# Eight heads of attention weighed in one go: two bursts of products behind each other, and twelve probability buffers

## The chip, the core and the metric

One NeuronCore of a Trainium2 chip runs the whole program in one launch. The metric is device time in microseconds (us), the median of several executions. The engines named below are PE (TensorE; its weight loads are shown apart as PEld), ACT (ScalarE), DVE (VectorE), POOL (GpSimd) and SP (the queue that issues most DMAs). Each engine works through its own list in the order in which it was written; the engines meet only at semaphores.

## What is computed

A transformer layer on `x` of 4 batches x 256 tokens x 128 features. Cut to what matters here:

```python
h = x @ (sum_g cond[b, g] * weight[g] * mask).T + bias        # conditioned input
Q, K, V = split_heads(h @ Wq, h @ Wk, h @ Wv)                 # 16 heads of 8
scores = einsum('bhqd,bhkd->bhqk', rope(Q), rope(K)) / sqrt(8)
attn = softmax(where(causal, scores, -inf))
x = x + einsum('bhqk,bhkd->bhqd', attn, V).reshape(B, S, D) @ Wo
y = top-2 mixture of gated MLPs of x, plus a shared one       # 3 x (128 -> 512 -> 128)
x = x + int8-quantized linear layer of y
```

## The kernel before

The four batches are worked one after the other, `b` = 0 to 3. Each has two phases that overlap a little at their borders.

**Attention (`phase2`, line 254).** For each of 16 heads PE writes transposed scores into one of three PSUM banks (`score`, line 914: a mask product at line 930 and two products at lines 931 and 933), ACT takes their exponential into a buffer `probs` (`softmax`, line 459, instruction at line 463), and PE multiplies the probabilities by the values, four heads at a time (`weigh`, line 936, products at line 948). One `weigh` is a burst of 16 weight loads and 16 matmuls, each on a quarter of the array's columns, so that the four heads lie side by side; it fills one of two banks, `OT_BANK[j % 2]`. DVE copies that bank to `oT_raw` (`raw`, line 657), PE transposes it into the one bank `OTOK` (`group_transpose`, line 954), and DVE divides by the sums into `o_tok` (`normalize`, line 662). A group transpose waits until the group before it has been normalized, as there is only one `OTOK`.

A score of head h from the fourth on waits for the exponential of head h - 3, whose bank it takes. `softmax` of head number m over all batches waits until the products that last read its buffer are done (line 462).

**Order within the phase.** `phase2` yields the steps; PE and DVE both follow it, each taking the steps that concern it. In the list below sN is the score of head N, pvJ the products of the J-th four heads, otrJ the transposes of that group (on DVE: the normalization), earlyN a block of scores in the other orientation for the next batch (`fill`), from which DVE takes row maxima (`row_max`, line 636), qtr the transposes of the quantized rows of the batch before, and ffn its output product. For batches 1 and 2, before the change:

```
s0..s6 pv0 s7 qtr s8 otr0 s9 s10 pv1 s11 ffn s12 otr1 s13 s14 pv2 s15 early0
otr2 early1 pv3 early2 otr3 early3
```

Batch 0 has no qtr and ffn, but one step `wq` (the quantized weight) after otr1, and DVE works out that weight ahead of its first `raw` (`quantized_weight`, line 582). Batch 3 has no early steps. On DVE the step pv3 is followed at once by the maxima of the next batch's first block (line 775), qtr is a copy (line 706) behind the long `quantize` (line 684), and ffn is `finish` (line 710).

After the list PE runs `project` (line 965): it transposes `o_tok` (line 974) once the last group is normalized, and multiplies by Wo (line 982), from which DVE makes the input of the second phase.

**Mixture (`unit`, line 832).** Twelve units of gate, up and down products; PE, ACT and DVE pass them on to each other, and the next batch's remaining score blocks and maxima lie in between. The maxima go back through PE, ACT and a DMA into `qst` before the next batch's first score.

Of the kernel before, what the change touches and what calls it, by code (L numbers as in the profile page):

```python
# [27 lines left out]
ACT = mybir.ActivationFunctionType  # L28
# [3 lines left out]
H, DK = 16, 8  # L32
# [15 lines left out]
FILLS = 4 + 8  # L48
DMAS = 2 * len(K_PARTS)
ONES_BF = float(np.array(0x3F803F80, np.uint32).view(np.float32))  # L50
PSLOTS = 8
GROUP = 4
PV_LAG = 3
AHEAD = 2
# [3 lines left out]
FIRST_ORDER = (0, 1, 4, 5, 6, 7, 2, 3, 8, 9, 10, 11)  # L58
EARLY = 7
HELD = 4  # L60
EARLY_AT = (H - 1, H + 1, H + 2, H + 4)

MAXIMA = ((4,), (5, 6), (7,), (8, 9), (10,), (11,))
# [2 lines left out]
def build(nc, cond, xT, cw, cmask, cbias, attn_w, swapped_w, experts, shared, fw, fbias, rope, identity, masks,  # L66
          out):
    with ExitStack() as ctx:
        def sb(name, shape, dt=F32):
            return ctx.enter_context(nc.sbuf_tensor(name, shape, dt))  # L70
# [52 lines left out]
        nmT = sb("nmT", [3 * H, S], BF16)  # L123
        probs = sb("probs", [128, PSLOTS, 384])
        oT_raw = sb("oT_raw", [128, 2, S])
# [23 lines left out]
        ST_BANK = (bank[3], bank[0], bank[2])  # L149
# [75 lines left out]
        def at_least(eng, s, n):  # L225

            if n > 0:
                eng.wait_ge(s, n)
# [25 lines left out]
        def phase2(b):  # L254


            for h in range(0 if b == 0 else 3, H + PV_LAG + 2):
                if h < H:
                    yield "score", h
                if b == 0 and h == 2:  # L260
                    yield "maxima", 1
                if h >= GROUP - 1 + PV_LAG and (h - PV_LAG) % GROUP == GROUP - 1:
                    yield "pv", (h - PV_LAG) // GROUP
                if h >= PV_LAG + 5 and (h - PV_LAG - 5) % 4 == 0:
                    yield "otr", (h - PV_LAG - 5) // 4
                if b == 0 and h == 12:
                    yield "wq", 0
                if b > 0 and h == 7:
                    yield "qtr", 0
                if b > 0 and h == 11:  # L270
                    yield "ffn", 0
                if b < B - 1 and h in EARLY_AT:
                    yield "early", EARLY_AT.index(h)

# [154 lines left out]
        def _(act):  # L429
# [14 lines left out]
            def gelu(b, u):  # L444
                n = UNITS * b + u
                act.wait_ge(gate_done, n + 1)
                at_least(act, act_ready, n - 1)
                nc.scalar.activation(gact[:, u % 2], GATE[:, 0:S], ACT.Gelu_apprx_tanh).then_inc(gelu_ready, 1)  # L448

            def maxima(b, g):  # L450
                n, rows = group_number(b, g), 3 * groups(b)[g][1]
                act.wait_ge(nmax_done, n + 1)
                at_least(act, nm_stacked, 16 * n)
                nc.scalar.activation(nmT[0:rows, :], nmax_bank(b)[0:rows, 0:S], ACT.Copy).then_inc(nmT_ready, 1)
                first, heads = groups(b)[g]
                act.wait_ge(nmT_ready, n + 1)
                nc.scalar.dma_start(qst[max_rows, b, first:first + heads, :], nmT[0:rows, :]).then_inc(nm_stacked, 16)

            def softmax(b, h):
                m = H * b + h  # L460
                act.wait_ge(score_done, m + 1)
                at_least(act, pv_done, (m - PSLOTS) // GROUP + 1)
                nc.scalar.activation(probs[:, h % PSLOTS], ST_BANK[h % 3][:, 0:384], ACT.Exp,  # L463
                                     scale=ISQ).then_inc(exp_ready, 1)

            def gate_hi(b, k):

                act.wait_ge(expert_in[k], 16 * (b + 1))
                nc.scalar.activation(w_hi[:, k, 0:I], expert_sb[k][:, 0:I], ACT.Copy)

            def up_hi(k):

                nc.scalar.activation(w_hi[:, k, I:2 * I], expert_sb[k][:, I:2 * I], ACT.Copy).then_inc(w_hi_ready, 1)  # L473
# [32 lines left out]
            for b in range(B):  # L506
                if b > 0:
                    for u in range(UNITS - HELD):
                        gelu(b - 1, u)
# [3 lines left out]
                if b > 0:  # L513
                    gelu(b - 1, UNITS - HELD)
                maxima(b, 0)
# [4 lines left out]
                if b > 0:  # L520
                    gelu(b - 1, UNITS - HELD + 1)
                    gate_hi(b, 0)
                    gelu(b - 1, UNITS - HELD + 2)
                    up_hi(0)
                    for u in range(UNITS - HELD + 3, UNITS):
                        gelu(b - 1, u)
# [11 lines left out]
        def _(dve):  # L538
# [84 lines left out]
            def product(b, u):  # L623
                m = UNITS * b + u
                k = u // C
                dve.wait_ge(gelu_ready, m + 1)
                dve.wait_ge(up_done, m + 1)
                at_least(dve, mix_done, m - 1)
                if k < TOPK:
                    ins = nc.vector.scalar_tensor_tensor(act_[:, u % 2], UP[u % 2][:, 0:S], gate_w[:, b, k:k + 1],  # L630
                                                         gact[:, u % 2], ALU.mult, ALU.mult)
                else:
                    ins = nc.vector.tensor_tensor(act_[:, u % 2], UP[u % 2][:, 0:S], gact[:, u % 2], ALU.mult)  # L633
                ins.then_inc(act_ready, 1)

            def row_max(b, f):
                dve.wait_ge(fill_done, FILLS * b + f + 1)
                t, heads, first = fill_heads(b, f)
                nc.vector.tensor_reduce(nmax[:, t, first:first + heads],  # L639
                                        S_BANK[f % 4][:].rearrange("p (h k) -> p h k", h=heads),  # L640
                                        AX.X, ALU.max, negate=True).then_inc(fill_read, 1)
# [98 lines left out]
            for b in range(B + 1):  # L740
                if b > 0:
                    if b < B:
                        row_max(b, 3)
                    for u in range(UNITS - HELD):
                        product(b - 1, u)
# [23 lines left out]
                for what, i in phase2(b):  # L769
                    if what == "wq":  # L770
                        quantized_weight_out()
                    elif what == "pv":
                        raw(b, i)
                        if i == H // GROUP - 1 and b < B - 1:
                            row_max(b + 1, 0)
                    elif what == "otr":
                        normalize(b, i)
                    elif what == "qtr":
                        q_transposed(b - 1)
                    elif what == "ffn":  # L780
                        finish(b - 1)
# [3 lines left out]
        def _(pe):  # L785
# [150 lines left out]
            def weigh(b, j):  # L936

                pe.wait_ge(exp_ready, H * b + GROUP * (j + 1))
                if b == 0 and j == 0:
                    pe.wait_ge(roped_ready, AHEAD)  # L940
                if j == 0:
                    pe.wait_ge(val_ready, b + 1)
                    at_least(pe, mix_read, b)
                at_least(pe, oraw_ready, 4 * b + j - 1)
                for t, cols, first in ((0, slice(0, S), 0), (1, slice(128, S), S)):
                    for i in range(GROUP):
                        h = GROUP * j + i
                        ins = pe.matmul(OT_BANK[j % 2][32 * i:32 * i + 32, cols], val[:, b, t, h, :],  # L948
                                        probs[:, h % PSLOTS, first:first + cols.stop - cols.start],
                                        start=(t == 0), stop=(t == 1),  # L950
                                        tile_position=(0, 32 * i), skip_group_check=True)
                ins.then_inc(pv_done, 1)
# [73 lines left out]
            for b in range(B + 1):  # L1026
# [33 lines left out]
                for what, i in phase2(b):  # L1060
                    if what == "score":
                        score(b, i)
                    elif what == "wq":
                        quantized_weight()
                    elif what == "pv":
                        weigh(b, i)
                    elif what == "otr":
                        group_transpose(b, i)
                    elif what == "qtr":
                        q_transpose(b - 1)  # L1070
                    elif what == "ffn":
                        output_layer(b - 1)
                    elif what == "early":
                        fill(b + 1, i)
                    elif what == "maxima":
                        maxima(b, i)
# [57 lines left out]
```

## Time and profile before

| | |
|---|---|
| median of 3 runs | 181.26 us (181.23, 181.26, 184.42) |
| profiled execution, its own time | 180.67 us |
| span from first to last instruction in it | 178.9 us |
| mean granted TensorE clock | 0.984 |
| PE busy | 153.3 us (86%) |
| PE weight loads busy | 126.0 us (70%) |
| DVE busy | 119.7 us (67%) |
| ACT busy | 79.0 us (44%) |
| POOL busy | 59.6 us (33%) |

What lies outside the span is 1.8 us. The four attention phases lie at 38 to 56, 75 to 92, 110 to 124 and 143 to 157 us of the span. PE's busy time overlaps itself, as matmuls are pipelined, so that 86% is no measure of how much of the time PE sets; for that one follows which wait ended last before an instruction.

### The profile page before, as it was taken

The numbers are of one execution on the slowest core, as the hardware profiler recorded it, in microseconds if no ns is written. First come the engines' busy times: TensorE is split into PE (matmuls) and PEld (weight loads), VectorE is DVE, ScalarE is ACT, GpSimd is POOL, SyncE is SP. The second block draws the span as 40 slices with busy tenths as digits, with TensorE's granted clock in tenths as the row PEclk, the third lists the DMA queues.
The fourth block names the chain that finished last, engine by engine and source line by source line (L and its number), as shares of the span: only waits on it lengthen the run. The fifth ranks groups of instructions, "written<-read, shape, count | busy, mean of one in ns | idle before, by whom it ended". The sixth has DMA issues, their size and how long they took to land.

```text
span 178.9 us, 3706 instructions
## 1 busy us (share of the span) xinstructions
PE 153.3 (86%) x1363; PEld 126.0 (70%) x1367; DVE 119.7 (67%) x306; ACT 79.0 (44%) x158; POOL 59.6 (33%) x51
## 2 busy tenths in 40 slices
PE   7897599718899999977999998999999799889941
PEld 7787488504565998945659987665898676679940
DVE  3878069999558993697689943769984276454363
ACT  1910543426470233864802248882233777523300
POOL 8343913999989000593220005004000500500000
PEclk9999999996999999999999999999999999999997
DMA  5803386231043033403300243010003600000001
GB/s 158 290 25 99 96 309 235 61 91 33 4 103 74 0 95 109 157 23 96 93 0 0 64 161 138 4 31 4 0 30 148 184 0 29 4 0 0 4 0 29
DMA packets 11153, 13.33 MB, mean 75 GB/s; under 512 B 1087, under 2 KB 9087, under 8 KB 11135
## 3 DMA queue, kind: packets, MB, share of 16 engines
q1 hardware_dynamic: 9248, 11.62, 20.9%
q10 hardware_dynamic: 1887, 1.48, 2.6%
q8 instruction: 11, 0.18, 0.4%
q14 instruction: 7, 0.06, 0.1%
HBM read 9.32 MB, written 0.52 MB: 55 GB/s over the span
## 4 chain that ended last, share of the span: by engine, by line
PE 56%; DVE 24%; DMA 11%; issue 4%; ACTq 2%; ACT 1%; SPq 0%; DVEq 0%
PE bank L841 16%; PE bank L877 11%; PE bank L948 6%; DVE nmax L639 6%; DMA qst<-nmT 5%; PE bank L930 4%; PE bank L901 4%; DMA xT_sb<-in_xT 4%; PE bank L931 3%; ACTq L287 2%; PE bank L898 2%; PE bank L961 2%; PE bank L805 2%; DMA kst<-parts 2%; DVE oT_raw L660 2%
## 5 line engine op out<-in xcount | busy, mean ns | idle before, releaser
L400 POOL TENSOR_TENSOR w_lo<-expert,w_hi 128x1024 fp32r<-128x1024 f32 x8 | 18.8, 2354 | 78.2 <-ACT w_hi L473 78.2
L448 ACT ACTIVATE gact<-bank 128x256 f32<-128x256 f32 x48 | 18.4, 383 | 48.5 <-PE bank L841 47.0
L639 DVE TENSOR_REDUCE nmax<-bank 128x2 f32<-128x512 f32 (+1 forms) x48 | 31.5, 682 | 6.2 <-PE bank L901 6.2
L463 ACT ACTIVATE probs<-bank 128x384 f32<-128x384 f32 x64 | 27.9, 494 | 14.7 <-PE bank L933 13.6
L841 PE MATMUL bank<-x_hi,w_hi 128*128 128x256 f32 x96 | 31.1, 326 | 1.8 <-ACT gact L448 1.1
L841 PE MATMUL bank<-x_lo,w_hi 128*128 128x256 f32 x96 | 26.6, 283 | 0.2
L841 PE MATMUL bank<-x_hi,w_lo 128*128 128x256 f32 x96 | 26.7, 280 | 0.0
L630 DVE SCALAR_TENSOR_TENSOR act_<-bank,gate_w,gact 128x256 f32<-128x256 f32 x32 | 15.4, 482 | 8.3 <-ACT gact L448 8.0
L841 PEld LDWEIGHTS bank<-x_hi,w_hi 128*128 128x128 f32 x96 | 18.1, 189 | 4.1 <-ACT gact L448 1.7
L930 PE MATMUL bank<-mask_sb,ident_bf 128*128 128x256 bf16 x64 | 18.1, 283 | 3.3 <-DMA qst<-nmT 1.6
L830 PE MATMUL bank<-ones 128*128 128x128 f32 x130 | 19.6, 302 | 1.0 <-POOL ones L386 1.0
L901 PE MATMUL bank<-kst,qst 128*128 128x256 bf16 (+1 forms) x128 | 18.2, 246 | 2.2 <-DMA kst<-parts 2.0
L877 PE MATMUL bank<-expert,act_ 128*128 128x128 f32 x128 | 19.4, 274 | 0.0
L830 PEld LDWEIGHTS bank<-ones 128*128 128x128 f32 x130 | 18.4, 216 | 1.3 <-POOL ones L386 1.0
L841 PEld LDWEIGHTS bank<-x_lo,w_hi 128*128 128x128 f32 x96 | 17.7, 188 | 1.0 <-DVE x_lo L682 1.0
L841 PEld LDWEIGHTS bank<-x_hi,w_lo 128*128 128x128 f32 x96 | 18.2, 189 | 0.0
L931 PE MATMUL bank<-qst,kst 128*128 128x256 bf16 x64 | 17.9, 280 | 0.0
L877 PEld LDWEIGHTS bank<-expert,act_ 128*128 128x128 f32 x128 | 16.9, 190 | 0.0
L898 PE MATMUL bank<-mask_sb,ident_bf 128*128 128x256 bf16 (+1 forms) x44 | 13.4, 305 | 1.7 <-DVE nmax L639 1.3
L633 DVE TENSOR_TENSOR act_<-bank,gact 128x256 f32<-128x256 f32 x16 | 6.8, 425 | 12.1 <-ACT gact L448 10.6
L948 PE MATMUL bank<-probs,val 128*32 128x256 f32 (+1 forms) x256 | 14.3, 344 | 0.0
L933 PE MATMUL bank<-qst,kst 128*128 128x128 bf16 x64 | 14.3, 224 | 0.0
(125 smaller groups left out, 253.2 us busy)
## 6 DMA issues: line engine op xcount, KB each, us to landing
expert<-in_experts SPq DMA_DIRECT2D x8, 768.0 KB, 4.4
qst<-parts SPq DMA_DIRECT2D x24, 64.0 KB
kst<-parts SPq DMA_DIRECT2D x18, 64.0 KB
shared_sb<-in_shared SPq DMA_DIRECT2D x1, 768.0 KB, 4.8
out<-res SPq DMA_DIRECT2D x4, 128.0 KB, 1.8
kst<-parts ACTq DMA_DIRECT2D x6, 64.0 KB
cw_sb<-in_cw ACTq DMA_DIRECT2D x1, 256.0 KB, 3.2
cw_sb<-in_cw SPq DMA_DIRECT2D x1, 256.0 KB, 3.6
```

Of the source, the lines that this page charges most:

```text
L400: nc.gpsimd.tensor_tensor(w_lo[:, k], w[:, 0:2 * I], w_hi[:, k].bitcast(F32), ALU.subtract)\
L448: nc.scalar.activation(gact[:, u % 2], GATE[:, 0:S], ACT.Gelu_apprx_tanh).then_inc(gelu_ready, 1)
L463: nc.scalar.activation(probs[:, h % PSLOTS], ST_BANK[h % 3][:, 0:384], ACT.Exp, scale=ISQ).then_inc(exp_ready, 1)
L639: nc.vector.tensor_reduce(nmax[:, t, first:first + heads], S_BANK[f % 4][:].rearrange("p (h k) -> p h k", h=heads), AX.X, ALU.max, negate= ...
L830: pe.matmul(idle[:, 0:128], ones[:], ones[:], start=True, stop=True)
L841: return pe.matmul(dst[:, 0:S], w[:, k, col:col + 128], x[:], start=start, stop=stop)
L877: ins = pe.matmul(MIX[:, 128 * t:128 * t + 128], act_[:, u % 2, 128 * t:128 * t + 128], w[:, 2 * I + 128 * c:2 * I + 128 * c + 128], start ...
L898: pe.matmul(dst[:, :, 128 * t:128 * t + 128], ident_bf[:], mask_sb[:, 0, 0:heads, :], start=True, stop=False, skip_group_check=True)
L901: ins = pe.matmul(dst[:, i, :], qst[:, b, first + i, 128 * t:128 * t + 128], kst[:, b, first + i, 0:128 * (t + 1)], start=False, stop=(i = ...
L930: pe.matmul(diag, ident_bf[:], mask_sb[:, 1, 0:2, :], start=True, stop=False, skip_group_check=True)
L931: pe.matmul(dst[:, 0:S], kst[:, b, h, 0:128], qst[:, b, h, :], start=False, stop=False, skip_group_check=True)
L948: ins = pe.matmul(OT_BANK[j % 2][32 * i:32 * i + 32, cols], val[:, b, t, h, :], probs[:, h % PSLOTS, first:first + cols.stop - cols.start] ...
```

## The change

`phase2` no longer yields one burst of products every four heads but two behind each other every eight heads: after s10 and after the last score. The group transposes get places of their own, at steps 12, 14, 19 and 20 of the loop. There are twelve probability buffers, and a buffer is chosen by the head's number over all batches. The order for batches 1 and 2 becomes:

```
s0..s7 qtr s8 s9 s10 pv0 pv1 s11 ffn s12 otr0 s13 s14 otr1 s15 early0
early1 pv2 pv3 early2 otr2 otr3 early3
```

```diff
-PSLOTS = 8
+PSLOTS = 12
+OTR_AT = (12, 14, H + 3, H + 4)
@@ phase2
-                if h >= GROUP - 1 + PV_LAG and (h - PV_LAG) % GROUP == GROUP - 1:
+                if h >= 2 * GROUP - 1 + PV_LAG and (h - PV_LAG) % (2 * GROUP) == 2 * GROUP - 1:
+                    yield "pv", (h - PV_LAG) // GROUP - 1
                     yield "pv", (h - PV_LAG) // GROUP
-                if h >= PV_LAG + 5 and (h - PV_LAG - 5) % 4 == 0:
-                    yield "otr", (h - PV_LAG - 5) // 4
+                if h in OTR_AT:
+                    yield "otr", OTR_AT.index(h)
@@ softmax
-                nc.scalar.activation(probs[:, h % PSLOTS], ST_BANK[h % 3][:, 0:384], ACT.Exp,
+                nc.scalar.activation(probs[:, m % PSLOTS], ST_BANK[h % 3][:, 0:384], ACT.Exp,
@@ weigh
-                                        probs[:, h % PSLOTS, first:first + cols.stop - cols.start],
+                                        probs[:, (H * b + h) % PSLOTS, first:first + cols.stop - cols.start],
```

## Rows read from the trace of the kernel before

**Rows 1.** The page's chain that ended last: shares of the span by engine.
```profile
PE 56%; DVE 24%; DMA 11%; issue 4%; ACTq 2%; ACT 1%; SPq 0%; DVEq 0%
```

**Rows 2.** Waits, whole span: waiting line <- line waited for: us, times, longest.
```profile
ACT probs L463 <- PE bank L933: 13.6, 21, 2.2
...
PE bank L991 <- DVE q_bf L699: 4.5, 2, 2.4
```

**Rows 3.** Timeline, batch 2, first burst: start, us, engine, line, names, count [idle before].
```profile
112.93 0.59 PEld L948 LDWEIGHTS bank<-probs,val 128*32 128x32 f32 x16 [0.16 <-ACT probs L463]
...
113.26 0.29 DVE L699 TENSOR_SCALAR q_bf<-q_tok 128x256 bf16<-128x256 f32 x1
...
113.72 0.10 PEld L930 LDWEIGHTS bank<-mask_sb,ident_bf 128*128 128x128 bf16 x1 [0.20 <-ACT probs L463]
...
113.95 0.15 PEld L991 LDWEIGHTS bank<-ident_bf,q_bf 128*128 128x128 bf16 x2
...
114.07 0.10 PEld L930 LDWEIGHTS bank<-mask_sb,ident_bf 128*128 128x128 bf16 x1
...
114.21 1.76 ACT L463 ACTIVATE probs<-bank 128x384 f32<-128x384 f32 x4 [0.56 <-PE bank L933]
```

**Rows 4.** Timeline, batch 2, from the second burst to the last score.
```profile
114.34 0.20 PEld L961 LDWEIGHTS bank<-ident,oT_raw 128*128 128x128 f32 x2
...
115.26 0.59 PEld L948 LDWEIGHTS bank<-probs,val 128*32 128x32 f32 x16 [0.16 <-ACT probs L463]
...
116.05 0.10 PEld L930 LDWEIGHTS bank<-mask_sb,ident_bf 128*128 128x128 bf16 x1 [0.20 <-ACT probs L463]
...
116.65 0.61 DVE L714 SCALAR_TENSOR_TENSOR fin<-bank,qstat,wscale 128x128 f32<-128x128 f32 x2
...
117.87 0.29 DVE L667 TENSOR_TENSOR o_tok<-bank,den 128x32 f32<-128x32 f32 x2
118.37 0.10 PEld L930 LDWEIGHTS bank<-mask_sb,ident_bf 128*128 128x128 bf16 x1 [0.20 <-ACT probs L463]
```

**Rows 5.** Timeline, batch 2, end of the phase: last burst to the transposes of o_tok.
```profile
119.86 0.59 PEld L948 LDWEIGHTS bank<-probs,val 128*32 128x32 f32 x16
...
120.78 0.42 DVE L660 COPY oT_raw<-bank 128x256 f32<-128x256 f32 x1 [0.73 <-PE bank L948]
...
121.12 0.68 DVE L639 TENSOR_REDUCE nmax<-bank 128x4 f32<-128x512 f32 x1
121.26 0.20 PEld L961 LDWEIGHTS bank<-ident,oT_raw 128*128 128x128 f32 x2 [0.18 <-DVE oT_raw L660]
...
121.74 0.21 DVE L665 RECIPROCAL den<-bank 128x8 f32<-128x8 f32 x1
...
122.32 0.20 PEld L974 LDWEIGHTS bank<-ident,o_tok 128*128 128x128 f32 x2
```

**Rows 6.** Timeline, batch 1, PE alone: transposes of the quantized rows; last score.
```profile
81.47 0.28 PE L991 MATMUL bank<-ident_bf,q_bf 128*128 128x128 bf16 x2 [2.15 <-DVE q_bf L699]
...
86.17 0.28 PE L930 MATMUL bank<-mask_sb,ident_bf 128*128 128x256 bf16 x1
```

**Rows 7.** Timeline, batch 0: two scores, first burst, first group transpose, last score.
```profile
40.88 0.42 PE L930 MATMUL bank<-mask_sb,ident_bf 128*128 128x256 bf16 x1
...
41.41 0.42 PE L930 MATMUL bank<-mask_sb,ident_bf 128*128 128x256 bf16 x1
...
42.08 1.48 PE L948 MATMUL bank<-probs,val 128*32 128x256 f32 x16
...
45.60 0.44 PE L961 MATMUL bank<-ident,oT_raw 128*128 128x128 f32 x2 [1.39 <-DVE oT_raw L660]
...
49.96 0.28 PE L930 MATMUL bank<-mask_sb,ident_bf 128*128 128x256 bf16 x1
```

**Rows 8.** Timeline, batch 3, PE alone: last score; transposes of o_tok.
```profile
151.06 0.28 PE L930 MATMUL bank<-mask_sb,ident_bf 128*128 128x256 bf16 x1
...
154.56 0.44 PE L974 MATMUL bank<-ident,o_tok 128*128 128x128 f32 x2 [0.18 <-DVE o_tok L667]
```

## Prediction

> **What bounds the kernel now.** I read the chain that ended last first, then the waits, then the timeline of each attention phase. The chain is PE and DVE by turns, with ACT at 1% [rows 1]: whatever the change does for the exponentials counts only where it moves a PE or DVE instruction that stands in that chain. The waits show what the change can act on. ACT waits 13.6 us for scores [rows 2], and the timeline shows why: at each burst PE leaves the scores for a while, ACT uses up the banks that were filled ahead and then stands 0.56 us [rows 3]. The other wait is PE's for the quantized rows, 4.5 us in two places (batch 1, and the end) [rows 2]; it lies in the order of the steps right behind the first burst.
>
> So I take each phase in two parts: when the last score s15 starts, and how long it is from there to the transposes of `o_tok`, at which everything after it hangs. In batch 2 these are 118.37 [rows 4] and 122.32 [rows 5], 3.95 us apart. What follows, up to the next batch's first score, starts from there and keeps its order, so I let it shift as a whole.
>
> **The price of a burst.** Its 16 weight loads take 0.59 us, with 0.16 us idle ahead of them; the next score starts 0.79 us after the first of them, 0.20 us idle included [rows 3]. The releaser given for both gaps is an exponential that had long ended, so I read them as the price of going from full-width to quarter-width tiles and back. Before, a phase pays both gaps up to four times; two bursts behind each other pay them once, 0.59 + 0.79 = 1.38 us. No row has two bursts in a row, so the second is bounded by 0.59 us (loads alone) and 0.95 us (both gaps again); I take 0.59, as nothing changes its tile shape. Eight joints save at most 8 x 0.36 = 2.9 us of PE. The Trainium skill says the same in its page TensorEngine Tiling (Array Packing), section Key Properties: a change of tiling mode drains the engine. The two gaps agree with it. Taken by itself that rule would give 180.7 - 2.9 = 177.8 us; whether it reaches the end is the question of the next paragraphs.
>
> **Batch 2 up to s15.** Without the first burst s7 takes its place at 112.93 [rows 3]. Behind s7 stands qtr, which needs `q_bf`: DVE ends it at 113.26 + 0.29 = 113.55 [rows 3]. Before, the burst covered that time; now PE waits until 113.60. The transposes take 0.12 us (113.95 to 114.07 [rows 3]), so s8 starts at 113.72, 0.35 us sooner than before. From s8 to the second burst it was 115.26 - 114.07 = 1.19 us, with otr0 in between, whose two weight loads take 0.20 us [rows 4]; without them 0.99. So pv0 starts at 114.71, pv1 at 115.30, and s11 at 116.09; before it was 116.05 [rows 4]. The burst that was removed comes back in full, and the saved gaps have gone to qtr. ACT gains nothing either: its wait moves from behind pv0 to behind pv1.
>
> Then the order turns on PE. A bank is copied 0.92 us after its burst began (119.86 to 120.78 [rows 5]) in 0.42 us, so the second copy ends at 115.30 + 0.92 + 0.42 = 116.64. DVE goes on as before: finish of the last batch from about 116.69 (before 116.65 [rows 4]), then a normalization, which ended at 117.87 + 0.29 = 118.16 [rows 4] and ends now at 118.20. Before it was that of group 1 and nobody stood behind it. Now it is that of group 0, and otr1 waits for it, with s15 queued behind otr1 on PE. So otr1 starts at 118.25 and s15 at about 118.45 to 118.50, where it stood at 118.37, although pv2 (0.95 us with both gaps) is gone from in front of it. I take +0.1 us.
>
> **From s15 on.** Before, s15 and pv3 were 119.86 - 118.37 = 1.49 us apart, with two early blocks and otr2 in between. Otr2 goes behind pv3, so pv2 starts 1.29 us after s15 and pv3 1.88. The copy of pv3's bank starts at 2.80 (0.92), the maxima that follow at 3.14 (120.78 to 121.12) and end at 3.82 [rows 5]. Before, the normalization of group 2 was done by then. Now it starts here: a reciprocal followed its transposes by 0.48 us (121.26 to 121.74), and PE went on 0.58 us after the reciprocal's start (121.74 to 122.32) [rows 5]. Otr2 is in time: pv3 + 0.79 for the burst and an early block, under 0.6 us by the 1.49 above, is 3.27, and with 0.48 it is 3.75, within 0.07 of the maxima's end. So: reciprocal of group 2 at 3.82, less the 0.06 by which the one before overlapped the maxima, 3.76; otr3, which waits for it, at 4.34; reciprocal of group 3 at 4.82; transposes of `o_tok` at 5.40. Before 3.95: **+1.45 us**. Early3 and the block after it wait on PE behind otr3, but as before they fill the last normalization's time. The bounds: if group 2's work were wholly covered by pv3 and its copy, only pv3's later start would be left, 1.88 - 1.49 = +0.4; if the second burst costs 0.95, it is +1.8.
>
> **Batches 1, 3 and 0.** In batch 1 PE waits 2.15 us for `q_bf` until 81.47 whatever stands ahead [rows 6], so there pv0 was wholly hidden. Now pv0 starts at 81.47 + 0.12 + 0.99 = 82.58, pv1 at 83.17, its copy ends at 84.51, and with the 1.56 us from finish to otr1 (116.69 to 118.25 above) s15 comes at about 86.35, before 86.17 [rows 6]: +0.2, and the end +1.45. In batch 3 s15 moves as in batch 2, +0.1. Behind it there are no early blocks and no maxima: pv2 0.4 us after s15, pv3 at 1.03 (the exponential takes until 0.98: 0.49 to its start, 113.72 to 114.21 [rows 3], and as much again), the copy from 1.95 to 2.37, reciprocal of group 2 then, otr3 at 2.95, reciprocal at 3.43, transposes at 4.01; before 154.56 - 151.06 = 3.50 [rows 8]: +0.5.
>
> Batch 0 gains. There PE stood 1.39 us in otr0 until 45.60, because DVE was busy with the quantized weight, and s9, s10 and pv1 waited behind it [rows 7]. Now otr0 comes after s12 and only otr1 and s15 remain behind it. Scores are slow there, 0.53 us each (40.88 to 41.41, at the lower clock of 1.2 GHz). Four of them from 42.08, where pv0 began [rows 7], last to 44.2 at most; two bursts to 45.6, two scores to 46.1; if the clock rises between, 45.6 to 45.9. With 1.06 us (0.48 + 0.58) to otr1 and 0.2 more, s15 is at 46.9 to 47.4, before 49.96 [rows 7]: -2.6 to -3.1, taken as -2.8. Its end costs +1.45 as in batch 2.
>
> **Twelve buffers** cost nothing: no row has ACT waiting for line 948, and the new order needs them only so that heads 8 to 10 can go on ahead of pv0.
>
> **The sum** in the profiled execution: batch 0 -1.35, batch 1 +1.65, batch 2 +1.55, batch 3 +0.6 = +2.45, so 180.67 + 2.45 = 183.1 us. That execution lies 0.6 us under the median of the runs, 181.26; in terms of the median I forecast **183.7 us**, +1.4%. About 2%, 3.6 us, is what a measurement of this kernel can tell from no change.
>
> **Rivals.**
> *The new waits are covered and the savings reach the end.* Eight joints at 0.36 and batch 0's -2.8, with nothing lost behind s15: 180.67 - 5.7 + 0.6 = 175.6 us. The place is otr3: it decides if group 2 is normalized before pv3's bank has been copied. For it speak the gaps around every burst and PE's 56% of the chain; against it that DVE takes copies and maxima first, by the written order. Chance 0.08. The rule of the Trainium skill's page TensorEngine Tiling (Array Packing) points this way.
> *The ends cost a third.* If the work on both groups overlaps so far that each end costs 0.4 us, the sum is -2.8 + 4 x 0.4 + 0.4 for the moved scores = -0.8: 180.5 us. For it: DVE idles 0.73 us ahead of its last copy [rows 5]. Against it: the chain of single steps above. Chance 0.20.
> *The second burst pays its gaps again* (0.95 us): eight times 0.36 on top of the forecast, 183.7 + 2.9 = 186.6 us. For it: nothing in the rows shows a burst without them. Against it: the tile shape stays. Chance 0.15.
> *The clock falls in the new waits of PE.* At the lower clock of batch 0 a score took 0.53 us, in batch 2 0.23 from s7 to the transposes behind it (113.72 to 113.95) [rows 3, 7]; 3 us of it in three phases, half of them lost, would add about 4.5, 188 us. Against it: 2.15 us of waiting in batch 1 [rows 6] was not followed by a lower clock (0.28 us for line 930 at s15, 0.42 in batch 0 [rows 6, 7]). Chance 0.02.
> My forecast has the remaining 0.55, with 182.4 to 185.0 as its own range.
>
> **The numbers.** The range from 180.4 to 185.6 holds the forecast, the third of the cost and the lower edge of the dearer burst, and leaves some 0.2 out. Slower by over 2% (above 184.9): 0.22; faster by over 2% (below 177.6): 0.08; within 2%: 0.70.
>
> **What would show it.** Right: line 961 waiting for `o_tok` (line 667) about 0.7 us ahead of s15 and 1 us ahead of otr3; two runs of line 948 without a gap; PE waiting at line 991 in batches 2 and 3; in batch 0 s15 some 2.8 us sooner; 5.4 us from s15 to line 974 in batches 0 to 2. Wrong: a gap between the bursts, a lower clock in batches 1 to 3, or a mixture phase that gets shorter or longer.

## The result, and the profile after

The changed kernel takes 185.7 us (median of 4 runs, 184.48 to 186.54) beside 181.95 us for the kernel before on the same chip (4 runs): a ratio of 1.021, interval 1.012 to 1.031. The ratios in this document leave out executions that took over 1.5% more than the fastest of the same kernel; the medians are over all. The forecast was 183.7 us with a range up to 185.6: the sign was as forecast, and the time lies 0.1 us above the range.

The profiled execution took 185.38 us, with a span of 183.6, 4.7 us longer than before. From its page, busy times, granted clock by slices and the chain that ended last:

```profile
PE 153.6 (84%) x1360; PEld 127.5 (69%) x1367; DVE 119.8 (65%) x306; ACT 78.6 (43%) x158; POOL 59.6 (32%) x51
...
PEclk9999999997999999987999999999999999999996
...
PE 54%; DVE 25%; DMA 10%; issue 4%; ACTq 3%; ACT 2%; SPq 0%; DVEq 0%
```

The engines did the same work and the chain has the same owners as in [rows 1]. What changed is who waits. Waits over the span (waiting line <- line waited for: us, times, longest); lines 963, 993 and 935 are the old 961, 991 and 933:

```profile
ACT probs L465 <- PE bank L935: 13.3, 16, 2.9
...
PE bank L993 <- DVE q_bf L701: 5.7, 4, 2.9
PE bank L963 <- DVE o_tok L669: 5.4, 7, 0.9
```

ACT's wait for scores is what it was (13.6 in [rows 2]), in fewer and longer pieces. PE's wait for the quantized rows has grown from two places to four, and PE has a wait of 5.4 us in seven places that before was not among its longer ones: group transposes that wait for the normalization of the group before.

Timeline of batch 2, which answers to [rows 3 to 5] (start, us, engine, line; first PE, then DVE):

```profile
116.03 0.29 PE L993 MATMUL bank<-ident_bf,q_bf 128*128 128x128 bf16 x2 [0.22 <-DVE q_bf L701]
...
117.07 1.51 PE L950 MATMUL bank<-probs,val 128*32 128x256 f32 x32
118.51 0.28 PE L932 MATMUL bank<-mask_sb,ident_bf 128*128 128x256 bf16 x1
...
120.76 0.41 PE L963 MATMUL bank<-ident,oT_raw 128*128 128x128 f32 x2 [0.65 <-DVE o_tok L669]
121.01 0.27 PE L932 MATMUL bank<-mask_sb,ident_bf 128*128 128x256 bf16 x1
...
122.25 1.51 PE L950 MATMUL bank<-probs,val 128*32 128x256 f32 x32
...
125.44 0.41 PE L963 MATMUL bank<-ident,oT_raw 128*128 128x128 f32 x2 [0.90 <-DVE o_tok L669]
...
126.47 0.44 PE L976 MATMUL bank<-ident,o_tok 128*128 128x128 f32 x2
```
```profile
119.11 0.61 DVE L716 SCALAR_TENSOR_TENSOR fin<-bank,qstat,wscale 128x128 f32<-128x128 f32 x2
...
120.33 0.29 DVE L669 TENSOR_TENSOR o_tok<-bank,den 128x32 f32<-128x32 f32 x2
...
124.17 0.68 DVE L641 TENSOR_REDUCE nmax<-bank 128x4 f32<-128x512 f32 x1
124.77 0.20 DVE L667 RECIPROCAL den<-bank 128x8 f32<-128x8 f32 x1
125.00 0.29 DVE L669 TENSOR_TENSOR o_tok<-bank,den 128x32 f32<-128x32 f32 x2
```

The steps that the prediction named for this batch are there: the two bursts without a gap (32 matmuls, 1.44 us to the next score), PE standing at line 993, otr1 waiting 0.65 us for `o_tok` ahead of s15 (121.01), otr3 waiting 0.90 us for it behind the last pair, as the reciprocal of group 2 (124.77) starts only behind the maxima (124.17).

By phases, from the traces (first score to last score, and last score to the transposes of `o_tok`, in us; the first score of batch 0 stands at 34.98 us of the kernel before, ahead of the rows shown of it):

| batch | before | changed | difference | predicted |
|---|---|---|---|---|
| 0 | 14.98 + 3.95 | 12.31 + 5.46 | -2.67 + 1.51 | -2.8 + 1.45 |
| 1 | 11.02 + 3.95 | 12.88 + 5.46 | +1.86 + 1.51 | +0.2 + 1.45 |
| 2 | 8.39 + 3.95 | 8.61 + 5.46 | +0.22 + 1.51 | +0.1 + 1.45 |
| 3 | 8.39 + 3.50 | 8.61 + 3.99 | +0.22 + 0.49 | +0.1 + 0.5 |

The sum is +4.65 us of the 4.7 by which the span grew, so the mixture phases kept their length. All but one of the terms lie within 0.15 us of the forecast. The odd one is batch 1. There the same pair of bursts takes 2.79 us, nearly twice as long as in the other batches, at a granted clock of 0.52, the lower level (1.2 GHz). Windows of the changed kernel: PE's wait for `q_bf`, then the pair, then what follows (us, busy time of PE, PEld, DVE, ACT and POOL, granted clock, DMA share, GB/s):

```profile
77.55:80.50 2.95, 0.02 (x1) 0.00 (x0) 2.88 (x4) 0.67 (x2) 2.74 (x4) 1.00 0.27 67
...
81.20:84.75 3.55, 3.55 (x39) 1.84 (x38) 0.66 (x2) 1.16 (x3) 0.00 (x0) 0.52 0.37 94
84.80:88.30 3.50, 2.80 (x29) 2.22 (x28) 2.08 (x10) 2.51 (x6) 0.00 (x0) 1.00 0.37 98
```

### The profile page after: what moved, and what is told of

The parts are those of the page before. It is cut to its first block, busy times and chain, and to the rows that moved or that the text cites. A ratio compares the mean times of both kernels' runs of the same rounds, so it can differ in the third digit from the quotient of the medians.

```text
span 183.6 us, 3699 instructions
## 1 busy us (share of the span) xinstructions
PE 153.6 (84%) x1360; PEld 127.5 (69%) x1367; DVE 119.8 (65%) x306; ACT 78.6 (43%) x158; POOL 59.6 (32%) x51
## 4 chain that ended last, share of the span: by engine, by line
PE 54%; DVE 25%; DMA 10%; issue 4%; ACTq 3%; ACT 2%; SPq 0%; DVEq 0%
PE bank L843 16%; PE bank L879 11%; PE bank L950 7%; DVE nmax L641 5%; DMA qst<-nmT 5%; DMA xT_sb<-in_xT 4%; PE bank L903 4%; PE bank L932 3%; ACTq L289 2%; PE bank L933 2%; PE bank L900 2%; DVE q_tok L698 2%; PE bank L963 2%; DVE o_tok L669 2%; PE bank L807 2%
## 5 line engine op out<-in xcount | busy, mean ns | idle before, releaser
L932 PE MATMUL bank<-mask_sb,ident_bf 128*128 128x256 bf16 x64 | 18.6, 291 | 3.1 <-DMA qst<-nmT 1.4
L933 PE MATMUL bank<-qst,kst 128*128 128x256 bf16 x64 | 18.5, 289 | 0.0
L662 DVE COPY oT_raw<-bank 128x256 f32<-128x256 f32 x16 | 6.7, 424 | 11.9 <-PE bank L950 11.9
L900 PE MATMUL bank<-mask_sb,ident_bf 128*128 128x256 bf16 (+1 forms) x41 | 12.3, 299 | 1.7 <-DVE nmax L641 1.3
```

Of the source, the lines that this page charges most:

```text
L900: pe.matmul(dst[:, :, 128 * t:128 * t + 128], ident_bf[:], mask_sb[:, 0, 0:heads, :], start=True, stop=False, skip_group_check=True)
L932: pe.matmul(diag, ident_bf[:], mask_sb[:, 1, 0:2, :], start=True, stop=False, skip_group_check=True)
L933: pe.matmul(dst[:, 0:S], kst[:, b, h, 0:128], qst[:, b, h, :], start=False, stop=False, skip_group_check=True)
```

## The experiments

Two questions: which part of the new order costs what, and whether the fall of the clock in batch 1 belongs to the change.

### The order, part by part

All runs of this part have twelve buffers.

**Only the buffers** (old order, twelve buffers).

```diff
-PSLOTS = 8
+PSLOTS = 12
-probs[:, h % PSLOTS]
+probs[:, m % PSLOTS]          # and the same index in weigh
```

> The kernel before with twelve probability buffers chosen by the head's number over all batches, and the old order. Theory 'the order alone makes the difference': the same time as before, ratio 1.00 within 0.3%, and each phase as long as before. Rival 'the larger set of buffers or their other places cost something': part of the 4 us shows here, exponentials or products get longer.

Ratio 1.004, interval 0.999 to 1.009. Batches 2 and 3 have their old lengths (8.40 + 3.94 and 8.39 + 3.50), so the buffers cost nothing there. But batch 1 took 12.38 us to its last score and not 11.02, and batch 0 took 16.40 and not 14.98. The granted clock was 0.50 in batch 0 from 40 to 48 us, where the trace ahead of the prediction has 0.50 and 0.65 from 40 to 44 us, and lower in batch 1 too: see the clock below.

**Only the first pair** (changed kernel with its second pair undone).

```diff
-  after s10: pv0 pv1      after s15: pv2 pv3       OTR_AT = (12, 14, H + 3, H + 4)
+  after s10: pv0 pv1      s14: pv2  s18: pv3       OTR_AT = (12, 14, 16, 20)
```

> The changed kernel with its first pair of bursts kept and the second pair undone: pv2 behind s14 again, otr2 and otr3 at their old places around pv3. Theory 'each phase ends later because otr3 waits for the normalization of group 2, which starts only behind the second pair': the stretch from the last score to the transposes of o_tok falls from 5.46 to about 3.95 us in batches 0 to 2 and from 3.99 to 3.5 in batch 3; pv2 ahead of s15 gives 0.3 us of each back; in all about 3.8 us faster than the changed kernel, ratio about 1.00, with the slow burst in batch 1 still there. Rival 'the first pair is what costs': the time stays near that of the changed kernel.

Ratio 0.998, interval 0.991 to 1.004. In batch 2 the last score comes after 8.70 us, and from there it is 4.12 us (5.46 with the pair); in batch 3 3.68. Last score and transposes of `o_tok` in batch 2:

```profile
117.58 0.27 PE L931 MATMUL bank<-mask_sb,ident_bf 128*128 128x256 bf16 x1
...
121.70 0.44 PE L975 MATMUL bank<-ident,o_tok 128*128 128x128 f32 x2
```

So the second pair is what costs, about 1.3 us in each of three batches, and without it the kernel is level with the one before. Pv2 ahead of s15 makes the way to the last score 0.1 us longer in batch 2, where 0.3 was expected. The slow pair in batch 1 that was expected did not come in this execution (11.40 us).

**Only the second pair** (old order up to s14).

```diff
-  s14: pv2  s18: pv3                  otr at 8, 12, 16, 20
+  after the last score: pv2 pv3       otr at 8, 12, 19, 20
```

> The other half: bursts pv0 and pv1 and their transposes at their old places, and only the second pair (pv2 and pv3 behind the last score, otr2 and otr3 behind them) as in the changed kernel. Theory 'the tail costs 1.5 us in three batches and 0.5 in the last, and the last score comes 0.93 us sooner as pv2 no longer stands ahead of it': +0.57 us in each of batches 0 to 2, -0.44 in batch 3, so +1.3 us, ratio about 1.007; the gain of batch 0 (2.7 us) is gone, and there is no low clock in batch 1. Rival 'the tail is cheap and the first pair costs': ratio 1.00 or below.

Ratio 1.009, interval 1.004 to 1.015. In batch 2 the last score comes 0.87 us sooner (7.52) and the end is 5.65 long, +0.83 us together; in batch 3 it is 7.51 + 4.20, -0.18. The direction is as expected, each end 0.2 us dearer. Batch 1 was to be free of the lower clock and was not: its second burst took 1.28 us, where one at the upper level takes 0.86.

**The transposes of group 1 behind the last score** (changed kernel).

```diff
-OTR_AT = (12, 14, H + 3, H + 4)
+OTR_AT = (12, H, H + 3, H + 4)
```

> The changed kernel with the transposes of group 1 moved from in front of the last score to behind it. Theory 'in batches 1 to 3 the last score waits about 0.65 us behind these transposes, which wait for DVE's normalization of group 0 behind finish': the last score comes about 0.9 us sooner in batches 1 to 3 (0.65 of waiting and 0.23 of transposes); the transposes then cost 0.2 us and their wait in the tail, where part of it is covered by the early blocks. Net about 0.3 to 0.7 us in each of the three, 1 to 2 us in all, ratio about 1.01 to 1.016. Rival 'the wait is only moved into the tail': no change against the changed kernel, the stretch from the last score to the transposes of o_tok grows by as much as the last score gains.

The median of its four executions is 184.82 us (kernel before on that chip: 181.61), too few and too far apart (182.81 to 186.26) for a ratio; the traced one took 184.04 us where the changed kernel's took 185.38. Batch 2 now reads 7.54 + 5.89 (8.61 + 5.46), batch 3 7.55 + 4.77 (8.61 + 3.99): 0.64 and 0.28 us less. The last score did stand behind otr1 for about a microsecond, and two fifths to three quarters of that came back in the tail.

**Transposes of the quantized rows behind the first pair** (changed kernel).

```diff
-                if b > 0 and h == 7:
+                if b > 0 and h == 10:          # qtr, now behind pv0 pv1
-                if b > 0 and h == 11:
+                if b > 0 and h == 12:          # ffn
```

> The changed kernel with the transposes of the quantized rows moved from behind s7 to behind the first pair of bursts, and the output product from behind s11 to behind s12. Theory 'the first pair gained nothing because PE stood at these transposes instead': in batch 1 s8, s9, s10 and both bursts run inside the wait, which shrinks from 2.94 to under 1 us, no low clock follows, and DVE normalizes group 0 ahead of finish, so that otr1 no longer waits; s15 of batch 1 comes 3 to 4.5 us sooner counted from its first score, that of batches 2 and 3 0.7 to 1.2 us sooner; the tails stay at 5.46 and 3.99. In all 4.5 to 6.5 us faster than the changed kernel, ratio 0.985 to 0.995. Rival 'the wait for the quantized rows only moves': no gain in batches 2 and 3, and about 1.3 us in batch 1 (ratio about 1.013).

Ratio 1.005, interval 1.000 to 1.010: well below the changed kernel's 1.021, but not the 0.985 to 0.995 expected. Batch 1 gained (8.45 to its last score). In batch 2 the last score came 0.66 us sooner (7.95) and the tail grew from 5.46 to 6.02. A PE row of its tail says why:

```profile
119.31 0.38 PE L903 MATMUL bank<-kst,qst 128*128 128x128 bf16 x4 [0.61 <-DVE res L720]
```

In batch 2 the first early block, a score block for batch 3, waits for `finish` of batch 1, which moved behind the normalization of group 0. The expectation had left that wait out.

**Batch 0's group transposes alone** (old order, single bursts).

```diff
-  otr at 8, 12, 16, 20 in all batches
+  otr at 11, 13, 16, 20 in batch 0
```

> The order of before (single bursts) with one difference: in batch 0 the first two group transposes stand behind s11 and s13 instead of s8 and s12; twelve buffers. Theory 'batch 0 gained because otr0 no longer stands in front of s9 while DVE makes the quantized weight, not because bursts are paired': batch 0 gains about 2.3 to 2.7 us by itself, all other phases stay as before, ratio about 0.986. Rival 'the gain of batch 0 needs the pair': ratio 1.00, or a gain of about 0.4 us, one pair of gaps.

Ratio 0.992, interval 0.987 to 0.997. Batch 0 takes 13.58 us to its last score: 1.40 us less than before, not 2.3 to 2.7. The changed kernel's 12.31 is another 1.27 us less. A burst that left for the tail (0.79 + 0.16) and the gaps saved at one joint (0.30, below) add up to about that; this sum is argued, and no run tests it. So about half of the gain of batch 0 is the wait for DVE's quantized weight, and the other half is, by that sum, mostly moved: its tail grows by 1.51. Batch 1 did not stay as before here: it took 12.58 us to its last score, again at the lower clock.

### The clock

**Idle products in batch 1's wait** (changed kernel).

```diff
                     elif what == "qtr":
+                        if b == 1:
+                            keep_warm(12)
                         q_transpose(b - 1)
```

> The changed kernel with twelve idle 128x128 products (line 832's kind, into a bank that is free there) ahead of the transposes of the quantized rows in batch 1, where PE stood still for 2.94 us. They compute nothing that is used. Theory 'the clock fell because PE stood still': the granted clock stays at 1.00 in the 3.6 us that showed 0.53, the double burst of batch 1 takes about 1.5 us instead of 2.79, and the time falls by about 1.3 us, ratio to the kernel before about 1.012 to 1.015. Rival 'two bursts in a row are themselves what lowers the clock or what runs slowly in batch 1, through POOL or the transfers that run there': the double burst stays at about 2.8 us and the time does not move.

Ratio 1.014, interval 1.005 to 1.022. PE is busy in the wait and the pair is as short as elsewhere; batch 1 takes 11.30 us to its last score in place of 12.88. PE rows of that stretch:

```profile
77.02 2.90 PE L832 MATMUL bank<-ones 128*128 128x128 f32 x24
...
81.15 1.51 PE L950 MATMUL bank<-probs,val 128*32 128x256 f32 x32
```

So the fall cost 1.58 us of that execution, and the pair is not slow by itself. Whether the change brought the fall is another question, which executions of both kernels answer.

**The changed kernel again, unaltered.**

> The changed kernel itself, unaltered, beside the others on one chip. Theory 'its own order costs about 3 us and the low clock comes on top in some executions of either kernel': ratio 1.015 to 1.020, about 184.5 to 185.5 us. Rival 'the change costs what the first comparison says, all of it through the order': 1.021 again.

Median 185.05 us beside 182.53 for the kernel before on that chip: 2.5 us apart; ratio 1.025, interval 1.016 to 1.034. Its traced execution (183.86 us) had the same wait in batch 1 and no fall behind it, and batch 1 took 11.29 us. Batch 0 took 13.09 us to its last score and not 12.31, at a granted clock of 0.50 from 38 to 44 us. Windows of batch 1's wait and of what followed:

```profile
77.90:80.70 2.80, 0.00 (x0) 0.00 (x1) 2.73 (x4) 0.52 (x2) 2.59 (x4) 1.00 0.28 70
80.70:84.20 3.50, 3.50 (x55) 2.68 (x56) 1.84 (x6) 1.79 (x5) 0.47 (x1) 1.00 0.38 96
```

**The kernel before again, unaltered** (one execution).

> A second look at the kernel before, unaltered. Theory 'its first trace was a lucky one': the granted clock falls behind batch 1's wait of 2.15 us, batch 1 takes about 12.4 us to its last score. Rival 'the first trace was typical': 11.02 again.

181.18 us; batch 1 took 12.15 us to its last score. Its wait is the 2.15 us of [rows 6] to the hundredth, and the clock is at the lower level right behind it. PE's row, and the window from there:

```profile
80.90 0.39 PE L991 MATMUL bank<-ident_bf,q_bf 128*128 128x128 bf16 x2 [2.15 <-DVE q_bf L699]
```
```profile
80.90:83.00 2.10, 2.10 (x12) 1.63 (x13) 1.30 (x6) 0.66 (x2) 0.47 (x1) 0.50 0.41 99
```

The run with the old order and twelve buffers shows the same: PE idle for 2.15 us until 82.90, then

```profile
83.20:86.60 3.40, 3.40 (x27) 1.86 (x25) 1.00 (x5) 1.47 (x3) 0.17 (x1) 0.52 0.36 93
```

A wait of 2.15 us was followed by the lower clock in four of five traces of single executions that have it (the kernel before again, only the buffers, only the second pair, batch 0's transposes alone; the trace ahead of the prediction is the fifth), a wait of 2.9 us in two of four (two traces of the changed kernel, the one with the first pair alone, and the one with otr1 moved). The fall strikes either order, in some executions and not in others. It comes with batch 1's wait for `q_bf`, which both orders have, and not with the change. The Trainium skill's page TensorE: Matmul & The Clock Gate, Part 1, says that the gate follows the engine's recent activity and is not reset when a kernel starts, so that how much of the same kernel runs at the lower clock varies from run to run. The four of five and two of four agree with it.

**Idle products in both kernels**, in batch 0's waits (ten ahead of the second maxima, five ahead of s4) and in batch 1's.

```diff
+                    if b == 0 and what == "score" and i == 4:
+                        keep_warm(5)
                     elif what == "maxima":
+                        pe.wait_ge(roped_ready, 2)
+                        keep_warm(10)
                         maxima(b, i)
                     elif what == "qtr":
+                        if b == 1:
+                            keep_warm(8)       # 12 in the changed kernel; 10 in a later run
```

> The kernel before with idle products wherever PE stands still long enough for the clock to fall: ten ahead of the second maxima's transposes and five ahead of s4 in batch 0, eight ahead of the transposes of the quantized rows in batch 1. They compute nothing that is used. Theory 'the low clock strikes the order of before too': granted clock 1.00 through batches 0 and 1, 1 to 2.5 us faster than before in the median, ratio about 0.990, and the times of its executions lie closer together. Rival 'only the changed order is struck': ratio 1.00.

> The changed kernel with the same idle products, twelve of them in batch 1. Both kernels are then compared at the upper clock. Theory: the order's own cost, phase by phase: batch 0 -1.2 us or somewhat less as the burst there is no longer slow, batch 1 +1.8, batch 2 +1.7, batch 3 +0.7, so about 3 us, 1.017 times the warmed kernel before. Rival 'the low clock was the larger part of the cost': under 1.5 us, 1.008 times the warmed kernel before.

In the traces at the upper clock the two take 180.31 and 182.96 us, spans of 178.5 and 181.2: the order costs 2.7 us. By phases it is -2.94 + 1.51 in batch 0, +0.28 + 1.51, +0.21 + 1.51 and +0.20 + 0.49, 2.77 together. The changed kernel gained by the products: ratio 1.009 (1.006 to 1.013), median 182.93. The kernel before did not (ratio 1.012, interval 1.003 to 1.020, median 182.48 beside 182.53), against expectation. Batch 0 explains part of it: it took 15.00 us as it did without them (14.98), although its clock now stayed at 1.00, so DVE's quantized weight sets its length there and not PE's clock. Why its other executions were slower, a second one shows in part.

> A second look at the kernel before with eight idle products in batch 1 (one traced execution). Theory 'the clock falls behind batch 1's wait in most of its executions': batch 1 from first to last score takes about 12.4 us instead of 11.02, with a granted clock of about 0.5 there. Rival: 11.02 again, with the time lost somewhere else.

181.70 us; batch 1 took 11.04 us, as the rival had it, so the products hold the clock up there. This time batch 0 took 16.51 us. Its clock was at 1.00 where the products stand and fell later, behind the wait for the first copied bank (windows):

```profile
44.00:46.00 2.00, 0.89 (x8) 0.71 (x8) 1.40 (x6) 0.14 (x1) 1.76 (x4) 1.00 0.00 0
46.00:48.00 2.00, 2.00 (x25) 1.23 (x24) 0.54 (x3) 1.04 (x3) 1.86 (x3) 0.66 0.00 0
48.00:50.00 2.00, 2.00 (x12) 1.64 (x11) 0.92 (x5) 0.85 (x3) 1.86 (x3) 0.50 0.30 72
```

> The kernel before with idle products as in the run with eight of them in batch 1, but ten there, so that no gap is left in that wait. Theory 'with eight a gap was left in which the clock could fall': now nearly all executions lie at 180 to 180.7 us with a mean clock of 0.99, ratio about 0.99, and the warmed changed kernel is 2.5 to 2.8 us above it. Rival 'the slower executions have another cause': again most at about 182.4 us.

> The changed kernel with the idle products, a second time, beside the kernel before with ten of them in batch 1. Theory: 182.8 to 183.0 us in nearly all executions, batch 1 to 3 as long as in its first trace, 2.5 to 2.8 us above the warmed kernel before. Rival 'the order costs less than the single traces say': under 1.5 us apart.

With ten products in batch 1 the kernel before has a median of 181.02 (before: 181.64; ratio 0.997, interval 0.993 to 1.001), not the 0.99 expected; five of its twelve executions took 181.6 us or more. Its four executions with a mean clock of at least 0.99 took 180.13 to 181.09 us; the seven of the changed kernel with products and a mean clock of at least 0.99, in its two series, 182.63 to 183.32. Their medians, 180.57 and 182.79, are 2.2 us apart, partly on different chips; the traces, with 2.7, say somewhat more. Either is the larger part of the difference measured, so the order's cost is real and the rival that the clock was the larger part of it falls. In the changed kernel's second series four of six executions took 185.56 to 186.66 us; why is not known, as only its first, 182.93 us, was traced.

### A version that beats both

**Single bursts, later transposes, in all batches.**

```diff
-  otr at 8, 12, 16, 20; qtr at 7; ffn at 11
+  otr at 11, 13, 16, 20; qtr at 10 (behind pv1); ffn at 12
```

> Single bursts at their old places, but in every batch the group transposes of groups 0 and 1 behind s11 and s13, the transposes of the quantized rows behind the second burst and the output product behind s12. Theory: batch 0 gains as in the run with its transposes alone moved (about 2.5 us); in batch 1 s7 to s10 and pv1 run inside the wait for the quantized rows and about 1 to 2 us is gained; batches 2 and 3 gain 0 to 0.5 us each; tails as before. Ratio about 0.975 to 0.985, faster than both kernels. Rival 'the waits of DVE decide in batches 1 to 3': only batch 0's gain is left, ratio about 0.986.

Ratio 0.986, interval 0.978 to 0.993, just short of the gain expected; median 178.66 us beside 181.61. Batch 0 takes 13.56 us to its last score and batch 1 9.55, as s7 to s10 and pv1 now run inside the wait for `q_bf`, of which 0.34 us is left. Batches 2 and 3 lose 0.45 us each (8.84), where a small gain was expected. The tails are the old ones.

**The same with the idle products of batch 0.**

> Single bursts with the later group transposes and the later transposes of the quantized rows (the run that was faster than both kernels), with the idle products of batch 0 on top; batch 1 needs none as PE waits only 0.34 us there. Theory: about 1 us faster than without them, ratio about 0.975 to 0.98, the fastest of all. Rival 'batch 0 is set by DVE's quantized weight, not by PE's clock': no gain, ratio about 0.985.

Ratio 0.985, interval 0.976 to 0.993; median 178.06 beside 182.53. Batch 0 gained 0.34 us (13.22). That is less than the microsecond expected, as DVE's quantized weight sets much of the length there. With the clock held up, the later transposes so take 15.00 us of batch 0 down to 13.22, and the changed kernel's order to 12.06.

## Why the prediction was right or wrong

**Right: where the time goes.** The second pair lengthens the end of a phase because otr3 waits for group 2's normalization, which starts behind the maxima: 5.46 us for 5.40 forecast, three times, and 3.99 for 4.01 in batch 3; undoing that pair alone brought the kernel level with the one before. The first pair gains nothing in batches 2 and 3, because PE stands at the quantized rows instead and s15 then stands behind otr1. The buffers cost nothing that batches 2 and 3 show. In batch 0 the size came out (-2.67 for -2.8), but the named cause, otr0 waiting behind DVE's quantized weight, was worth 1.40 us of it by itself.

**Right: the price of a joint.** A pair takes 1.44 us to the next score (1.38 forecast) where two single bursts with the gap ahead of the second take 0.79 + 0.16 + 0.79 = 1.74 [rows 3]: 0.30 us saved at each joint. The rule of the Trainium skill's page TensorEngine Tiling (Array Packing), Key Properties, that a change of tiling mode drains the engine, agrees with the 0.30 us; at the end of the kernel none of the saving arrived.

**Wrong: the clock.** The step that failed is the sentence that 2.15 us of waiting in batch 1 was not followed by a lower clock, with a chance of 0.02 for the rival that rests on it. It read one execution's row as a property of the kernel, and it gave no price to the wait's growth to 2.94 us once pv0 had left it. In four of five traces the same wait was followed by the lower clock, which costs 1.1 to 1.6 us each time, and in two of four the longer one; a lower clock in batches 1 to 3 was among the prediction's own signs of being wrong. So the trace under the sum was a favourable one, and the 0.6 us between it and the median of three runs was too small a bridge: in the later series the kernel before had medians of 181.6 to 182.9. The profiled execution of the changed kernel was struck, and 1.6 of the 4.7 us between the two spans are that. Of the 2.0 us between forecast and median, 0.7 is that the kernel before had a median of 181.95 with a fourth execution and not 181.26, and 0.6 the small terms below. The remaining 0.7 is not assigned: which executions were struck is known only for those that were traced, and six more executions of the changed kernel had a median of 185.05 us, inside the range, so the miss by 0.1 us is partly chance.

**Mis-sized: small terms, all one way.** The order itself cost 3.06 us by the phases of the table (batch 1 at the upper clock, 11.29 + 5.46), where the sum was +2.45: batch 0 -1.16 for -1.35, batch 1 +1.78 for +1.65, batch 2 +1.73 for +1.55, batch 3 +0.71 for +0.6. With the idle products it is 2.7. The range took its upper end from a dearer second burst, which did not come, and had no room for the clock.

## What to carry to other kernels

Issuing two bursts behind each other saves the gap between them, but it moves the first one to where the second is, and everything that was spread out between them (copies, transposes, a single-buffered normalization) then stands in a row behind both; look at what the last of them releases before counting the gap. What covered a wait by chance, here a burst in front of the quantized rows, must be priced when it is moved. And before a sum is built on one trace, see where the engine stands still for a microsecond or two: whether the clock falls behind it differs from execution to execution, and one trace shows only one of the outcomes.

## What the runs showed of the hardware that was not expected

The lower clock can follow a wait of only 2.15 us of PE, but need not: the same row, to the hundredth, was followed by a granted clock of 1.00 in one execution of the kernel before and 0.50 in another, and 2.93 us by 1.00 in an execution of the changed kernel. A pair of bursts takes 2.79 us at the lower level (1.2 GHz) and 1.51 at the upper (2.4 GHz). Idle products in the wait kept the clock up in all six traces that had them in batch 1.
